# State space layer: where the heads' products, the transposes and the state's contribution stand in TensorE's order

### Which function is being tuned?

```python
proj = jnp.einsum('bld,pd->blp', hidden_states, in_proj_w)   # gate | x, B, C | dt
xBC = jax.nn.silu(conv)            # conv: 4 taps along the tokens
dt_p = jax.nn.softplus(dt + dt_bias)
dA = jnp.exp(dt_p * A)
...
def step(state, inp):              # for each token
    state = state * dA_t[..., None, None] + dtx_t[..., None] * B_t[:, :, None, :]
    y_t = jnp.einsum('bhpn,bhn->bhp', state, C_t)
...
y = y + x * D
yn = y * rsqrt(mean(y * y) + EPS) * norm_weight * silu(gate)   # mean over a group of 512
out = jnp.einsum('bli,di->bld', yn, out_proj_w)
```

### What was edited?

On TensorE, the eight heads' products are issued one at a time behind the 5th to 12th matmul of the gate's twelve. The four transposes of the normed output are issued behind the 9th to 12th matmul of the step's first projection (in a step without a projection, behind the gate's 1st to 4th). The four transposes of the next chunk's x are issued within the output projection, except where the next chunk opens a half of the sequence. The state's contribution stands ahead of the gate. The heads wait for `xdt` by a semaphore of their own instead of for GpSimd's whole set of products. ScalarE scales the state's contribution ahead of the gate's tanh, and VectorE sums y ahead of its work on the gate.

```diff
+                def wide(dst, a_hi, a_lo, w_hi, w_lo, between):
+                    n = 0
+                    for kt in range(KT):
+                        for a, w in ((a_hi, w_hi), (a_lo, w_hi), (a_hi, w_lo)):
+                            r = pe.matmul(dst, a(kt), w(kt), start=n == 0, stop=n == 3 * KT - 1)
+                            if n == 3 * KT - 1:
+                                r.then_inc(between["done"], 1)
+                            if n in between:
+                                between[n]()
+                            n += 1
+                def turn_out(it, k):
+                    if k == 0:
+                        pe.wait_ge(x_tm_ready, START + it + 2)
+                        pe.wait_ge(yn_ready, START + it + 1)
+                    r = pe.transpose(bank[2][:, k * P:(k + 1) * P], yn[:, k * P:(k + 1) * P], ident[:])
+                    if k == XT - 1:
+                        r.then_inc(yt_done, 1)
...
+                def head(it, h):
+                    if h == 0:
+                        pe.wait_ge(m_ready, it + 1)
+                        pe.wait_ge(xdt_ready, it + 1)
+                        pe.wait_ge(ss_ready, START + it)
+                    r = pe.matmul(bank[7][:, h * MP:(h + 1) * MP], decay[:, h, :], xdt[:, h * MP:(h + 1) * MP],
+                                  start=True, stop=True, skip_group_check=True)
+                    if h == HPG - 1:
+                        r.then_inc(intra_done, 1)
...
-                        pe.wait_ge(yt_ready, START + (it if start else it - 1))
-                        pe.wait_ge(x_tm_ready, START + it)
-                        for k in range(XT):
-                            r = pe.transpose(bank[2][:, k * P:(k + 1) * P], xbc[s][:, k, ck], ident[:])
-                        r.then_inc(xtr_done, 1)
+                        if c % CPH == 0 or first and c == 1:
+                            pe.wait_ge(yt_ready, START + (it if start else it - 1))
+                            for k in range(XT):
+                                turn_x(it, c, k)
...
-                        tokens(bank[at % 2][:], c, wg_hi, wg_lo).then_inc(gate_done, 1)
-                        at += 1
                         pe.wait_ge(state_ready, it + 1)
...
                         pe.matmul(bank[6][:], xbc[s][:, XT + 1, ck], state[:], start=True, stop=True
                                   ).then_inc(inter_done, 1)
-                        pe.wait_ge(m_ready, it + 1)
-                        pe.wait_ge(pool_x, START + it + 1)
-                        pe.wait_ge(ss_ready, START + it)
-                        for h in range(HPG):
-                            r = pe.matmul(bank[7][:, h * MP:(h + 1) * MP], decay[:, h, :], xdt[:, h * MP:(h + 1) * MP],
-                                          start=True, stop=True, skip_group_check=True)
-                        r.then_inc(intra_done, 1)
+                        bank_read(g, at, uses)
...
+                        heads = {4 + h: lambda h=h: head(it, h) for h in range(HPG)}
+                        early = {n - 8: turn for n, turn in turning.items()}
+                        wide(bank[at % 2][:], lambda k: xhi[:, k, tok], lambda k: xlo[:, k, tok],
+                             lambda k: wg_hi[:, k, :], lambda k: wg_lo[:, k, :], {"done": gate_done, **early, **heads})
+                        at += 1
...
-                            project_out(it - 1)
+                            ahead = (c + 1) % CPH != 0
+                            project_out(it - 1, {2 + 2 * k: lambda k=k: turn_x(it + 1, c + 1, k) for k in range(XT)}
+                                        if ahead else {})
                         if c < TT - 1:
                             pe.wait_ge(inter_used, START + it + 1)
+                            pe.wait_ge(pool_x, START + it + 1)
```

VectorE (ScalarE's order changes alike):

```diff
+                        dve.wait_ge(inter_used, START + it + 1)
+                        dve.wait_ge(intra_done, START + it + 1)
+                        dve.tensor_tensor(yv[:], yv[:], bank[7], ALU.add)
+                        dve.drain()
+                        dve.wait_ge(pool_x, START + it + 1)
+                        dve.tensor_tensor(yv[:], yv[:], xd[:], ALU.add).then_inc(y_ready, 1)
                         dve.wait_ge(gate_th, it + 1)
                         dve.scalar_tensor_tensor(out=g_th[:], in0=g_th[:], scalar=1.0, in1=bank[at % 2],
                                                  op0=ALU.add, op1=ALU.mult).then_inc(gate_used, 1)
...
-                        dve.wait_ge(inter_used, START + it + 1)
-                        dve.wait_ge(intra_done, START + it + 1)
-                        dve.tensor_tensor(yv[:], yv[:], bank[7], ALU.add)
...
+                        dve.drain()
                         dve.wait_ge(rg_ready, it + 1)
```

More of the change, by code:

```diff
@@ L250, in build @@
         au_ready, d_done, decay_ready, m_ready = (sem(n) for n in ("au_ready", "d_done", "decay_ready", "m_ready"))
-        pool_x = sem("pool_x")
+        pool_x, xdt_ready = sem("pool_x"), sem("xdt_ready")
         inter_done, inter_used, intra_done, y_ready = (
@@ L917, in bank_read @@
                         pe.wait_ge(gate_used, START + (b * MG + g) * TT + (n + 1))
-                def turn_out(it):
-                    pe.wait_ge(yn_ready, START + it + 1)
-                    for k in range(XT):
-                        r = pe.transpose(bank[2][:, k * P:(k + 1) * P], yn[:, k * P:(k + 1) * P], ident[:])
-                    r.then_inc(yt_done, 1)
-                def project_out(it):
+                def wide(dst, a_hi, a_lo, w_hi, w_lo, between):
[8 more added lines that the diff above has]
+                            n += 1
@@ new lines, in turn_out, with turn_x @@
+                def turn_out(it, k):
[5 more added lines that the diff above has]
+                        r.then_inc(yt_done, 1)
+                def turn_x(it, c, k):
+                    s, ck = c // CPH, slice(c % CPH * P, (c % CPH + 1) * P)
+                    if k == 0:
+                        pe.wait_ge(x_tm_ready, START + it)
+                    r = pe.transpose(bank[2][:, k * P:(k + 1) * P], xbc[s][:, k, ck], ident[:])
+                    if k == XT - 1:
+                        r.then_inc(xtr_done, 1)
@@ L926, in project_out @@
+                def project_out(it, between):
                     pe.wait_ge(yt_ready, START + it + 1)
[L927 to L930, removed]
+                    wide(bank[3][:], lambda q: yt_hi[:, q, :], lambda q: yt_lo[:, q, :],
+                         lambda q: wy_hi[:, q, :], lambda q: wy_lo[:, q, :], {"done": mo_done, **between})
@@ L965, in m_group @@
                             decays(it)
-                        turned = start
+                        turning = {} if start else {8 + k: lambda k=k: turn_out(it - 1, k) for k in range(XT)}
                         while uses[at][0] == "proj":
@@ L970, in m_group @@
                             bank_read(g, at, uses)
[L971 to L974, removed]
+                            ft, half_ = n % CT, 1 if n < CT else 0
+                            if n >= CT:
                                 pe.wait_ge(m_split, b * (MG * W_PER_G) + (g + 1) * W_PER_G + (ft + 1))
-                                features(bank[at % 2][:], wx_hi[:, ft, :], wx_lo[:, ft, :], 0).then_inc(proj_done, 1)
+                            tok = slice(half_ * HALF, (half_ + 1) * HALF)
+                            wide(bank[at % 2][:], lambda k: wx_hi[:, ft, k * P:(k + 1) * P],
+                                 lambda k: wx_lo[:, ft, k * P:(k + 1) * P],
+                                 lambda k: xhi[:, k, tok], lambda k: xlo[:, k, tok], {"done": proj_done, **turning})
+                            turning = {}
                             at += 1
[L978 to L981, removed]
                         if start:
                             decays(it)
[L984 to L990, removed]
-                        tokens(bank[at % 2][:], c, wg_hi, wg_lo).then_inc(gate_done, 1)
-                        at += 1
                         pe.wait_ge(state_ready, it + 1)
@@ L998, in m_group @@
                                   ).then_inc(inter_done, 1)
-                        pe.wait_ge(m_ready, it + 1)
-                        pe.wait_ge(pool_x, START + it + 1)
-                        pe.wait_ge(ss_ready, START + it)
-                        for h in range(HPG):
-                            r = pe.matmul(bank[7][:, h * MP:(h + 1) * MP], decay[:, h, :], xdt[:, h * MP:(h + 1) * MP],
-                                          start=True, stop=True, skip_group_check=True)
-                        r.then_inc(intra_done, 1)
+                        bank_read(g, at, uses)
+                        if c == 0:
+                            pe.wait_ge(m_split, b * (MG * W_PER_G) + g * W_PER_G + (CT + KT))
+                        tok = slice(c * P, (c + 1) * P)
+                        heads = {4 + h: lambda h=h: head(it, h) for h in range(HPG)}
[3 more added lines that the diff above has]
```

(23 more changed lines are left out.)

### What does the profiler show before the change?

How to read it: one execution, slowest core, us unless ns; L and a number is a source line. 1 busy time by engine, 2 the same in 40 slices (tenths; PEclk the granted TensorE clock), 3 DMA queues, 4 the chain that set the end, 5 groups by cost and what they waited for, 6 DMA issues and landing times.

```text
span 4138.1 us, 61540 instructions
## 1 busy us (share of the span) xinstructions
PE 3813.2 (92%) x18088; PEld 2789.9 (67%) x18088; DVE 2753.9 (67%) x5102; ACT 1706.8 (41%) x3555; POOL 1816.2 (44%) x1977
## 2 busy tenths in 40 slices
PE   7899899799999999979889998997999999999797
PEld 5444588577777777767654446875777777777676
DVE  5657455677777777764655655556777777777645
ACT  1434411455555555541214443114555555555412
POOL 1111444266655665553211124433565555655532
PEclk9867899899999999999987868998999999999998
DMA  3221111101010011011132111111011100110111
GB/s 81 47 35 23 63 45 33 33 26 37 28 33 20 26 36 28 23 36 54 38 68 44 32 50 34 46 32 39 21 37 33 28 26 20 36 33 18 47 43 36
DMA packets 84630, 151.95 MB, mean 37 GB/s; under 512 B 16488, under 2 KB 18616, under 8 KB 84432
## 3 DMA queue, kind: packets, MB, share of 16 engines
q1 hardware_dynamic: 82320, 145.38, 13.3%
q10 hardware_dynamic: 2112, 4.19, 0.3%
HBM read 119.37 MB, written 4.19 MB: 30 GB/s over the span
## 4 chain that ended last, share of the span: by engine, by line
PE 71%; issue 8%; DVE 8%; ACT 4%; DVEq 2%; POOL 2%; POOLq 1%; DMA 1%; SPq 1%; ACTq 1%; PEldq 0%; PEld 0%
PE banks L591 16%; PE banks L592 15%; PE banks L593 15%; PE banks L1004 4%; PE banks L841 4%; PE banks L822 3%; PE banks L799 3%; PE banks L997 2%; DVE conv L1643 2%; PE banks L1017 2%; DVEq L1646 1%; PE banks L939 1%; PE banks L940 1%; ACT conv L1203 1%; DVE conv L1640 1%
## 5 line engine op out<-in xcount | busy, mean ns | idle before, releaser
L1643 DVE SCALAR_TENSOR_TENSOR conv<-banks,cpar,conv 128x509 f32<-128x509 f32 (+2 forms) x576 | 428.6, 744 | 113.4 <-ACT conv L1203 98.3
L1169 ACT ACTIVATE probs<-banks 128x1024 f32<-128x1024 f32 (+3 forms) x384 | 298.7, 810 | 282.4 <-PE banks L822 281.4
L1967 POOL TENSOR_SCALAR_AFFINE_SELECT probs<-probs 128x256 f32<-128x256 f32 x256 | 104.3, 408 | 664.8 <-ACT probs L1169 664.4
L1430 DVE TENSOR_TENSOR Y<-banks,Y 128x512 f32<-128x512 f32 x368 | 253.3, 691 | 160.6 <-PE banks L593 160.1
L2032 POOL TENSOR_TENSOR state<-state,gt 128x512 f32<-128x512 f32 x112 | 133.5, 1192 | 505.4 <-PE banks L997 505.4
L591 PE MATMUL banks<-xhi,f_hi 128*128 128x512 f32 x800 | 325.0, 406 | 30.9 <-POOL f_lo L1846 16.6
L799 PE MATMUL banks<-stack_k,stack_q 48*128 48x512 f32 (+3 forms) x768 | 299.1, 466 | 39.0 <-DVE mx L1563 9.7
L591 PE MATMUL banks<-xhi,wx_hi 128*128 128x512 f32 x768 | 314.2, 409 | 6.8 <-DVE conv L1643 6.6
L592 PE MATMUL banks<-xhi,f_lo 128*128 128x512 f32 x800 | 320.3, 400 | 0.0
L593 PE MATMUL banks<-xlo,f_hi 128*128 128x512 f32 x800 | 320.2, 400 | 0.0
L592 PE MATMUL banks<-xhi,wx_lo 128*128 128x512 f32 x768 | 308.1, 401 | 0.0
(11 more groups left out here) (219 smaller groups left out, 10134.6 us busy)
## 6 DMA issues: line engine op xcount, KB each, us to landing
m_raw<-in_w_mamba SPq DMA_DIRECT2D x224, 256.0 KB, 2.6
f_raw<-in_w_ffn SPq DMA_DIRECT2D x50, 768.0 KB, 4.6
x_next<-in_x SPq DMA_DIRECT2D x6, 1024.0 KB, 8.6
stack_q<-X SPq DMA_DIRECT2D x96, 64.0 KB, 2.4
stack_k<-X SPq DMA_DIRECT2D x96, 64.0 KB, 2.5
wqk_raw<-in_w_attn SPq DMA_DIRECT2D x8, 512.0 KB, 3.5
stack_q<-part_hi SPq DMA_DIRECT2D x64, 64.0 KB, 2.4
stack_k<-part_hi SPq DMA_DIRECT2D x64, 64.0 KB, 2.5
```

Of the source, the lines that this page charges most:

```text
L1169: act.activation(probs[n % 2][:, 2 * p:2 * p + 2, 0:w], banks[:, 2 * p:2 * p + 2, 0:w], ACT.Exp, scale=1.0 / HD ** 0.5).then_inc(exp_done[ ...
L1430: dve.tensor_tensor(Y[:, i, :], bank[6 + i % 2], Y[:, i, :], ALU.add).then_inc(f["dn_used"], 1)
L1643: r = dve.scalar_tensor_tensor(out=rest, in0=src[:, 0:HALF - lag], scalar=cpar[:, o:o + 1], in1=rest, op0=ALU.mult, op1=ALU.add)
```

### How long did it take before?

| what | value |
| --- | --- |
| time, median of 3 runs | 4126.65 us (4126.3 to 4149.99) |
| the profiled execution: its own time | 4139.81 us |
| the profiled execution: its span | 4138.1 us |
| PE busy | 3813.2 us, 92% |
| PEld (weight load) busy | 2789.9 us, 67% |
| DVE busy | 2753.9 us, 67% |
| ACT busy | 1706.8 us, 41% |
| POOL busy | 1816.2 us, 44% |
| chain that ended last | PE 71%, issue 8%, DVE 8%, ACT 4% |
| stretch 1300 to 1700 us, within the state space layer | PE busy 387.91 of 400 us, granted clock 0.99 |

### Did it help?

Run time stayed within half a per cent, down by 0.39%.

The changed kernel takes 4119.29 us (median of 17 executions), against 4134.31 us of the kernel before (17 executions, some of them in the same sessions). The ratio is 0.9961, with a 95% interval of 0.9942 to 0.998: 8 to 24 us faster. A second set gave 0.9955 (0.9937 to 0.9974). The median before differs from the 4126.65 us of the first three executions because more executions stand behind it. This program's time scatters by 34 to 45 us from one execution to the next, together with the mean granted clock (0.926 to 0.939 for the changed kernel), while the steps of groups 2 to 7 in the state space layer repeat within some 0.1 us in two profiles of the changed kernel (the first step of a sequence within 0.6 us). So the profiles are compared step by step. Layer times are those of one profiled execution of each kernel.

A forecast was written before the change was run, and what follows sets the result against it. TensorE was taken to bound the state space layer, so only its work and waits count: some 34 us less gate wait, 8 us more gather wait, mixing nothing, 26 us less in sum; predicted 4100 us, range 4040 to 4185.

The forecast's parts named there:

- a wait in front of the gate: Gate's first matmul waiting for the convolution to free its PSUM bank, 41.9 us in all; more cover saves some 34 us.
- a new wait for VectorE: Product of B and C waits until VectorE, with gate work newly in front, has gathered the output projection: 8 us.
- I give the mixing nothing: Heads and transposes among wide matmuls on TensorE: weight loads hidden in one place stand bare in another, gain zero.
- TensorE bounds the layer and only its waits count: State space layer: TensorE is busy 387.91 of 400 us, so only its own work and its waits count.
- mixing narrow with wide matmuls is free on TensorE: Heads between wide matmuls on TensorE: the sum per head stays as it was; eight heads take 1.70 us.
- The forecast's own rival: Each narrow-wide change costs (0.32 us instead of 0.23): about 135 us more, 4235 us; slower by over 1% had chance 0.25.
- 41.9 us, about 0.65 us at each of the 64 gates that follow two projections: Gate's first matmul: its total wait for the convolution's PSUM bank, spread evenly over the gates following two projections.
- A cover grown by 0.5 us: Ahead of the gate: the state's contribution (0.85 us) moved there, convolution delayed 0.3 us; about 0.5 us net, some 34 us.
- the convolution 0.3 us later: Step's first projection: three of four output transposes lie ahead of its end, delaying the convolution 0.3 us.

### Why was the prediction right in its direction and wrong in its terms?

The forecast was 4100 us, 26 us less than the 4126.65 us known before the change was measured; over 17 executions each it was 4119.29 us against 4134.31, so 15 us less (8 to 24). The measured time lies in the forecast range of 4040 to 4185 us, and the direction and "within 1%" hold. The forecast added up a wait in front of the gate, 34 us shorter, a new wait for VectorE, 8 us longer, and nothing for mixing narrow products into wide ones. The step that failed is the last one, "I give the mixing nothing": with the mixing undone and the rest of the change kept, the layer took 22.5 us less.

The main cause of the measured outcome: the product of the state, moved ahead of the gate, stands in the wait that opens each group. With that move alone the kernel before fell to 0.9921 of its time (about 33 us) and its layer shortened by 28.6 us: the opening wait fell from 2.10 to 1.25 us, and the half clock behind it, in nine steps for 1.5 us each, was gone. The other parts of the change give back more than half of it: the changed layer is only 13.2 us shorter.

- That TensorE bounds the layer and only its waits count: held for the steps within groups, once the clock is counted among what a wait costs. In the layer's last group the norm's statistics on VectorE decide.
- That mixing narrow with wide matmuls is free on TensorE: held as a count. A head and a wide matmul take 0.46 us from start to start, mixed or in blocks. The forecast's own rival said that each switch between shapes costs the 0.09 us by which the first wide matmul behind a block of heads is late, and put that at 135 us (13 switches in 128 steps come to 150 us at that price). The 0.46 us refute it: a head between wide ones takes no more than the 0.22 us it takes in a block. That mixing without the moved product cost 134.5 us in the layer is near the rival's figure by chance; those are waits. The Trainium skill, "TensorE: Matmul & The Clock Gate", section "LDWEIGHTS (loading the stationary operand)", puts a weight load at its columns over 1.2 GHz, an estimate of 0.107 us for 128; the starts in the trace agree, 0.11 us apart from one pass of a head to the next.
- "I give the mixing nothing" for the whole kernel: this step failed. It counts TensorE's own time and leaves out that a block of heads is cover for other engines. With heads and transposes mixed in and the state's product not moved ahead, the layer took 134.5 us more than before the change: TensorE's wait for VectorE's gather of the output projection rose from 14.0 to 69.6 us, and the one ahead of the gate from 45.2 to 66.4. With the state's product ahead, undoing the mixing gained 22.5 us: 7.7 in the first groups, 8.2 in groups 2 to 7, 6.6 in the last ones.
- "41.9 us, about 0.65 us at each of the 64 gates that follow two projections": the mean hid the shape. The gates that open groups 2 to 8 wait 2.0 to 2.1 us each, 29 us together; of the others those in a group's third step wait 0.7 us, those in the first groups' opening steps 0.6 us and the rest 0.1. A cover grown by 0.5 us would not have closed the long ones. In the changed kernel 0.80 us of them is left in groups 2 to 7: the state's product takes 0.86 us, and the convolution ends 0.9 us earlier (8.40 us behind the product of B and C instead of 9.28); the weights' split on GpSimd is now the limit. The forecast had the convolution 0.3 us later; its first projection did end 0.3 us later. The sum for these waits, 34 us, came out near by chance: the idle time in front of the gate fell by 32.7 us, but part of it came back elsewhere.
- Not priced at all: the half clock behind the opening waits, nine steps of 1.5 us in the profiled execution. With redundant matmuls in these waits and nothing else changed, all nine were gone and the layer was 13.2 us shorter. The Trainium skill, "TensorE: Matmul & The Clock Gate", section "Wait — 56ns, not 53.3ns?", has a cold 512-column matmul at 426.7 ns from start to start; the trace agrees, with 0.43 us. Warm it states 215.7 ns; this float32r product takes 0.23 us, and the measurement decides.
- The new wait for the gather, put down at 8 us: over both sequences the idle time there rose from 14.0 to 30.0 us, so by 16. Mis-sized by half. With the state's product alone moved it was 23.4 us.
- Not foreseen: the first groups of the two sequences lost 4.5 us each, mainly in the first step, where heads inside the gate wait 3.88 us for the decays; and the statistics moved behind the sum of y cost about 6 us at the end of each sequence. With the heads of the first step in a block again and the statistics ahead of the sum, the layer was 18.2 us shorter. With the state's product alone moved the first groups lost 1.8 us each, so a part of the 4.5 us is not the mixing's.

### What carries over to other kernels?

Before spreading a block of narrow matmuls between wide ones, ask what other engines do in its shadow: it may be the cover for the next wait. Moving one independent product into an existing wait brought more here than the whole change did. Read idle time by its longest pieces, not by its mean, and look at the granted clock behind each piece: a 2.1 us hole cost 1.5 us again afterwards in nine of 14 cases here. When an engine's queue is reordered for the common step, check the first and the last step by themselves.

### What did the runs show of the hardware that was not expected?

- TensorE's clock fell with a delay. In the kernel before it was granted 1.00 in the 2 us of a wait that opens a group, 0.92 in the next 2 us and 0.50 in the two after, with TensorE fully busy. Behind 9 of 14 waits of 2.0 to 2.1 us it fell, behind 5 it did not. With the wait filled by redundant matmuls, and 0.1 to 0.3 us of idle time left, it fell behind none; nor did it behind the 14 waits of 1.1 to 1.25 us in the kernel with the state's product alone moved.
- The wait that opens a group comes from a slow convolution: its small operations on VectorE, where they met an instruction of GpSimd, lasted until that instruction ended. VectorE's and GpSimd's timelines of the kernel before:

```profile
1332.33 0.76 DVE L1640 SCALAR_TENSOR_TENSOR conv<-carry,cpar,conv 128x3 f32<-128x3 f32 x1 [1.39 <-ACT conv L1203]
1333.02 0.73 DVE L1643 SCALAR_TENSOR_TENSOR conv<-banks,cpar,conv 128x509 f32<-128x509 f32 x1
1333.83 0.85 DVE L1640 SCALAR_TENSOR_TENSOR conv<-carry,cpar,conv 128x2 f32<-128x2 f32 x1
...
1337.08 0.21 DVE L1640 SCALAR_TENSOR_TENSOR conv<-carry,cpar,conv 128x3 f32<-128x3 f32 x1
```

```profile
1332.03 1.04 POOL L2021 TENSOR_TENSOR xd<-x_tm,gd 128x512 f32<-128x512 f32 x1
1333.37 2.52 POOL L1993 TENSOR_TENSOR wg_lo<-m_raw,wg_hi 128x512 fp32r<-128x512 f32 x2 [0.29 <-ACT wg_hi L1192]
```

The same stretch in the changed kernel:

```profile
1348.96 0.25 DVE L1669 SCALAR_TENSOR_TENSOR conv<-carry,cpar,conv 128x3 f32<-128x3 f32 x1 [1.74 <-ACT conv L1232]
...
1349.94 0.22 DVE L1669 SCALAR_TENSOR_TENSOR conv<-carry,cpar,conv 128x2 f32<-128x2 f32 x1
```

```profile
1348.15 1.04 POOL L2052 TENSOR_TENSOR xd<-x_tm,gd 128x512 f32<-128x512 f32 x1
1350.00 2.54 POOL L2023 TENSOR_TENSOR wg_lo<-m_raw,wg_hi 128x512 fp32r<-128x512 f32 x2 [0.81 <-ACT wg_hi L1221]
```

Operations on 2 or 3 columns, with both inputs in SBUF, take 0.76 and 0.85 us beside GpSimd's products in the kernel before and 0.21 us when it is idle. Over that whole trace the 144 such operations on 1 to 3 columns with GpSimd idle take 0.21 to 0.23 us, and the 96 that lie wholly beside its work 0.28 to 1.08 us, with a median of 0.61. Each of the 114 that take over 0.24 us ends 0.01 to 0.02 us behind the end of a GpSimd instruction: 1333.09 against 1333.07 for the first one above, 1334.68 against 1334.66 for the second, where the first of the two splits ends. In the changed kernel the first comes when GpSimd's product is nearly over (1349.19) and the second just ahead of the split, and they take 0.25 and 0.22 us; so the convolution takes 3.0 us instead of 4.2. The wide ones, which read PSUM, take 0.73 to 0.75 us beside GpSimd as well as without it. The Trainium skill, "GPSIMD Engine Reference", section "2. Architecture", says that GpSimd's SBUF ports are shared with VectorE; the trace fits that, but no run here took GpSimd's work away, so that the ports are the reason is argued and not shown.
